# Recommender tower on 8 cores: all 12 whole tables split into high and low halves, gathered rows moved back in the order, one subtraction for most low halves, rounding six fills ahead

## The diff under test

Tables 0 to 2 are split like the other nine, so that all 12 go through ScalarE's rounding and VectorE's subtraction. ScalarE rounds tables 0 and 1 between its copies to `behind`, and the other tables up to six fills ahead instead of four. Tables 0, 1 and 11 keep two subtractions for their low halves, and the other tables have one for the whole. The gathered groups stand later in the order of the fills.

```diff
--- before.py
+++ after.py
@@ -49,11 +49,11 @@
 NPLACE = 2
 
 
-NATIVE = [0, 1, 2]
-SPLIT = [3, 4, 5, 6, 7, 8, 9, 10, 11]
-assert sorted(NATIVE + SPLIT) == list(range(NHOT))
+SPLIT = list(range(NHOT))
+
+FIRST_READ = [0, 1, 2]
 NHIGH, NLOW = 5, 4
-AHEAD = 4
+AHEAD = 6
 SPLIT_CH = max(NCH[t] for t in SPLIT)
 
 
@@ -100,8 +100,8 @@
 
 
 
-EARLY = [("O", 0), ("O", 1), ("T", 0, 0), ("O", 2), ("O", 3), ("T", 0, 1), ("O", 4), ("O", 5), ("T", 0, 2),
-         ("O", 6), ("T", 0, 3), ("O", 7), ("O", 8), ("T", 1, 0), ("O", 9), ("T", 1, 1), ("O", 10), ("O", 11)]
+EARLY = [("O", 0), ("O", 1), ("O", 2), ("T", 0, 0), ("O", 3), ("O", 4), ("T", 0, 1), ("O", 5), ("O", 6), ("O", 7),
+         ("T", 0, 2), ("O", 8), ("T", 0, 3), ("O", 9), ("T", 1, 0), ("O", 10), ("T", 1, 1), ("O", 11)]
 
 LATE = [("T", 1, 2), ("T", 1, 3)]
 FILLS = EARLY + LATE
@@ -191,9 +191,9 @@
         early_sb = sb("early_sb", [P, EARLY_WIDTH])
         ident_sb, dense_t = (early_sb[:, EARLY_PARTS[name]] for name in ("ident", "dense_t"))
 
-        spare = raw[:, 0:CH0[len(NATIVE)], :].rearrange("p c e -> p (c e)")
+        spare = raw[:, 0:CH0[len(FIRST_READ)], :].rearrange("p c e -> p (c e)")
         SPARE_PARTS, spare_width = laid_out(h1=NH1 * BLK, z=DENSE * BLK, h2=NH2 * BLK)
-        assert spare_width <= CH0[len(NATIVE)] * P and NATIVE == LAID[0:len(NATIVE)]
+        assert spare_width <= CH0[len(FIRST_READ)] * P and FIRST_READ == LAID[0:len(FIRST_READ)]
         h1, z, h2 = (spare[:, SPARE_PARTS[name]].rearrange("p (k b) -> p k b", b=BLK) for name in ("h1", "z", "h2"))
         weights_sb = sb("weights_sb", [P, WEIGHT_WIDTH])
         w2_sb, w3_sb, b1_sb, b2_sb = (weights_sb[:, WEIGHT_PARTS[name]] for name in ("w2", "w3", "b1", "b2"))
@@ -278,6 +278,14 @@
         def low_of(t):
             return tab_lo[SPLIT.index(t) % NLOW]
 
+        def low_parts(t):
+
+            half = NCH[t] // 2
+            return [(0, half), (half, NCH[t])] if t in (0, 1, NHOT - 1) else [(0, NCH[t])]
+
+        def lows_until(t):
+            return sum(len(low_parts(u)) for u in SPLIT if u <= t)
+
         def wait_buffer(engine, t, buffers):
 
             if SPLIT.index(t) >= buffers:
@@ -306,7 +314,7 @@
                 load_tables(n)
             sp.dma_start(weights_sb[:], d["weights"]).then_inc(weights_in, 16)
 
-            sp.wait_ge(table_lo, 2 * (SPLIT.index(W1_TABLES[-1]) + 1))
+            sp.wait_ge(table_lo, lows_until(W1_TABLES[-1]))
             sp.dma_start(w1_sb, d["w1"].rearrange("p (k h) -> p k h", h=H1)).then_inc(w1_in, 16)
 
             for s in range(NTILE):
@@ -409,11 +417,15 @@
                 nc.scalar.activation(h2[:, 0, cols(s)], second_bank(s, 0), ACT.Relu, bias=b2_sb[:, 0:1]
                                      ).then_inc(h2_by_scalar[s], 1)
 
+
+            rounded = 0
             for j in range(NPAIR_HOT):
                 keep_behind(j)
-
-
-            rounded = 0
+                if j > 0 and rounded < PAIR:
+                    make_high(rounded)
+                    rounded += 1
+
+
             for n in range(NEARLY):
                 while rounded < len(SPLIT) and FILL_OF[SPLIT[rounded]] - AHEAD <= n:
                     make_high(SPLIT[rounded])
@@ -466,8 +478,7 @@
             def make_low(t):
                 dve.wait_ge(table_hi, SPLIT.index(t) + 1)
                 wait_buffer(dve, t, NLOW)
-                half = NCH[t] // 2
-                for c in (slice(0, half), slice(half, NCH[t])):
+                for c in (slice(*part) for part in low_parts(t)):
                     nc.vector.tensor_tensor(low_of(t)[:, c, :], raw_of(t)[:, c, :],
                                             high_of(t)[:, c, :].bitcast(F32), ALU.subtract).then_inc(table_lo, 1)
 
@@ -479,8 +490,7 @@
             for j in range(NPAIR_HOT):
                 make_hot(j)
                 for t in pair_tables(j):
-                    if t in SPLIT:
-                        make_low(t)
+                    make_low(t)
 
             place_dots(0, 0)
             last = len(FILLS) - 1
@@ -518,24 +528,17 @@
                 if FILLS[n][0] == "O":
                     t = FILLS[n][1]
                     pe.wait_ge(hot_made, t // PAIR + 1)
-                    if t in NATIVE:
-                        pe.wait_ge(tables_in[LOAD_OF[t]], 16)
-                    else:
-                        pe.wait_ge(table_lo, 2 * SPLIT.index(t) + 1)
+                    lows = [first for first, _ in low_parts(t)]
                 else:
                     _, s, g = FILLS[n]
                     pe.wait_ge(early_in, 16)
                     pe.wait_ge(gathered[s][g], 16 * len(members(g)))
                 if n >= NZBANK:
                     pe.wait_ge(emptied, n - NZBANK + 1)
-                if FILLS[n][0] == "O" and t in NATIVE:
+                if FILLS[n][0] == "O":
                     for c in range(NCH[t]):
-                        last = nc.tensor.matmul(bank[:, 0:BLK], raw_of(t)[:, c, :], hot_chunk(t, c).bitcast(F32),
-                                                start=(c == 0), stop=(c == NCH[t] - 1))
-                elif FILLS[n][0] == "O":
-                    for c in range(NCH[t]):
-                        if c == NCH[t] // 2:
-                            pe.wait_ge(table_lo, 2 * SPLIT.index(t) + 2)
+                        if c in lows:
+                            pe.wait_ge(table_lo, lows_until(t) - len(lows) + lows.index(c) + 1)
                         nc.tensor.matmul(bank[:, 0:BLK], high_of(t)[:, c, :], hot_chunk(t, c),
                                          start=(c == 0), stop=False)
                         last = nc.tensor.matmul(bank[:, 0:BLK], low_of(t)[:, c, :], hot_chunk(t, c),
```

## What the kernel has to compute

```python
e = jnp.stack([tbl_0[ids[:, 0]], tbl_1[ids[:, 1]], ..., tbl_25[ids[:, 25]]], axis=1)   # (2048, 26, 128)

def _L0_rec_ref(sparse_x, dense_x):
    combined = jnp.concatenate([sparse_x, dense_x[:, None, :]], axis=1)
    interact = jnp.einsum('bfd,bgd->bfg', combined, combined)
    return interact[:, _TRIU_I, _TRIU_J]          # the 351 pairs above the diagonal

z = _L0_rec_ref(e, r_dense_x).reshape(2048, -1)
h = jnp.concatenate([z, r_dense_x], axis=1)
h = jnp.maximum(h @ W_top1 + b_top1, 0.0)         # 479 -> 512
h = jnp.maximum(h @ W_top2 + b_top2, 0.0)         # 512 -> 256
y = h @ W_top3                                    # 256 -> 1
```

## Where the time went without the edit

| what | value |
|---|---|
| time, median of 3 executions | 79.27 us (79.11 to 79.48) |
| the profiled execution's own time | 79.27 us |
| its span on the slowest core (core 3) | 77.1 us (all cores 75.2 to 77.1) |
| TensorE (PE) busy | 64.2 us, 83% |
| VectorE (DVE) busy | 45.4 us, 59% |
| ScalarE (ACT) busy | 38.6 us, 50% |
| GpSimd (POOL) busy | 38.2 us, 50% |
| chain that ended last | PE 77%, issue 7%, DVE 5%, DMA 4%, ACT 3% |

### Profiler output for the unedited kernel

One profiled execution on the slowest core, in us unless ns is written; L12 is line 12 of the kernel. 1 busy time (PEld: TensorE's weight loads), 2 busy tenths in 40 slices (PEclk: granted clock), 3 DMA queues, 4 the chain that ended last, 5 costly groups with the idle time before them and its releaser, 6 DMA issues.

```text
span 77.1 us, 1651 instructions; the slowest of 8 cores (75.2 to 77.1 us)
## 1 busy us (share of the span) xinstructions
PE 64.2 (83%) x644; PEld 58.4 (76%) x644; DVE 45.4 (59%) x126; ACT 38.6 (50%) x82; POOL 38.2 (50%) x56
## 2 busy tenths in 40 slices
PE   0019299999999999778998998859699999999990
PEld 0006077888889999677997897849499999999960
DVE  1064995060699799999999930009799971011130
ACT  3307700530693698993579631107999981110211
POOL 1037888877888887888888887720000000000000
PEclk9999999999999999999999999999999999999999
DMA  1799989999999999995111111210001000000000
GB/s 24 223 285 312 288 298 322 306 287 331 336 332 319 328 325 297 396 342 204 47 34 34 43 34 34 55 47 13 0 13 22 13 13 0 0 9 0 0 0 1
DMA packets 2840, 11.49 MB, mean 149 GB/s; under 512 B 1188, under 2 KB 1317, under 8 KB 2193
## 3 DMA queue, kind: packets, MB, share of 16 engines
q1 hardware_dynamic: 1882, 9.38, 37.9%
q0 software_dynamic: 896, 1.84, 8.6%
q10 hardware_dynamic: 55, 0.18, 1.0%
HBM read 11.29 MB, written 0.00 MB: 146 GB/s over the span
## 4 chain that ended last, share of the span: by engine, by line
PE 77%; issue 7%; DVE 5%; DMA 4%; ACT 3%
PE dots L533 18%; PE dots L539 12%; PE dots L541 11%; PE dots L552 11%; PE dots L563 9%; PE dots L545 5%; PE dots L571 5%; DMA ids_lim<-ids_cold 4%; DVE hot L461 4%; PE dots L561 3%; PE dots L566 2%; ACT embT L393 2%; PE dots L577 1%; PE dots L511 1%; ACT behind L382 1%
## 5 line engine op out<-in xcount | busy, mean ns | idle before, releaser
L349 POOL DMA_INDIRECT emb<-tbl,ids_ok x28 | 30.2, 1080 | 11.9 <-DVE ids_ok L447 4.6
L461 DVE TENSOR_SCALAR hot<-behind 128x512 fp32r<-128x512 f16 (+1 forms) x54 | 19.5, 433 | 5.0 <-PE dots L533 3.2
L539 PE MATMUL dots<-hot,tab_hi 128*128 128x256 f32 x82 | 20.6, 291 | 0.5 <-issue 0.5
L541 PE MATMUL dots<-hot,tab_lo 128*128 128x256 f32 x82 | 19.9, 282 | 0.0
L539 PEld LDWEIGHTS dots<-hot,tab_hi 128*128 128x128 f32 x82 | 15.6, 191 | 0.9 <-issue 0.9
L541 PEld LDWEIGHTS dots<-hot,tab_lo 128*128 128x128 f32 x82 | 15.7, 191 | 0.0
L533 PE MATMUL dots<-hot,raw 128*128 128x256 f32 x48 | 13.7, 452 | 1.5 <-DVE hot L461 1.5
L471 DVE TENSOR_TENSOR tab_lo<-raw,tab_hi 128x640 fp32r<-128x640 f32 (+1 forms) x18 | 12.6, 758 | 2.8 <-ACT tab_hi L388 2.8
L533 PEld LDWEIGHTS dots<-hot,raw 128*128 128x128 f32 x48 | 10.9, 232 | 4.0 <-DVE hot L461 2.0
L393 ACT COPY embT<-dots 128x256 f32<-128x256 f32 x12 | 7.6, 633 | 11.9 <-PE dots L541 5.5
L388 ACT CAST tab_hi<-raw 128x1280 fp32r<-128x1280 f32 (+1 forms) x9 | 10.8, 1200 | 5.2 <-DMA raw<-hot_tables 5.2
(11 more groups left out here) (31 smaller groups left out, 45.1 us busy)
## 6 DMA issues: line engine op xcount, KB each, us to landing
raw<-hot_tables SPq DMA_DIRECT2D x2, 1280.0 KB
raw<-hot_tables SPq DMA_DIRECT2D x1, 1664.0 KB
raw<-hot_tables SPq DMA_DIRECT2D x1, 1536.0 KB, 11.7
raw<-w SPq DMA_DIRECT2D x1, 1536.0 KB
raw<-hot_tables SPq DMA_DIRECT2D x2, 512.0 KB, 4.1
weights_sb<-weights SPq DMA_DIRECT2D x1, 516.0 KB
emb<-tbl,ids_ok POOLq DMA_INDIRECT x28
early_sb<-early SPq DMA_DIRECT2D x1, 192.0 KB
```

The source lines that it names most:

```text
L349: nc.gpsimd.indirect_dma_start(emb[s][:, n, :], None, cold_tables[n], bass.IndirectOffsetOnAxis(ids_ok[:, s, n:n + 1], 0),).then_inc(gathe ...
L461: last = nc.vector.tensor_scalar(hot[j % NPLACE][:, BLK * at:BLK * (at + len(ts))].rearrange("p (t b) -> p t b", b=BLK), behind[:, ts[0]:t ...
L539: nc.tensor.matmul(bank[:, 0:BLK], high_of(t)[:, c, :], hot_chunk(t, c), start=(c == 0), stop=False)
L541: last = nc.tensor.matmul(bank[:, 0:BLK], low_of(t)[:, c, :], hot_chunk(t, c), start=False, stop=(c == NCH[t] - 1))
```

## Measured

The edit cost 3.8% of the run time.

The changed kernel is slower: 82.24 us (the median of 82.08, 82.24 and 82.48) beside 79.27 us for the kernel before, a ratio of 1.0376 with a 95% interval of 1.0319 to 1.0433, that is about 3.0 us more. The forecast was 77.4 us. Executions in the chip's slower state are left out of these medians (83.42 and 83.58 us after, 80.33 us before), and the profiled execution, of 83.42 us with a span of 81.2 us on core 5, is one of them. TensorE's clock was low for part of its time on four cores, so rows of other cores are shown too.

The account below looks back on a forecast made before the run. The prediction took VectorE to bound the fills from 20 to 45 us, held back at the front. Front -1.9, saved subtractions -0.7 and end +0.7 gave -1.9 us, so 77.4 us, range 76.3 to 78.9.

Parts of the forecast that it names:

- the gathers taken as they were: GpSimd's gathers beside the fills: they issue until about 50.6 us and leave room for little more than 2 us.
- one subtraction instead of two: VectorE's low halves: an estimated 0.1 us saved seven times on the bound engine, 0.7 us in all.
- The gain at the front: Before pair 2 on VectorE: without the float32 fills of tables 0 and 1 it starts 1.9 us earlier, about 18.1.
- The price at the end: Table 10's fill waits for a whole low half, 0.75 us more than for the first part; counted as +0.7 us.
- The prediction's way to a slower kernel: ScalarE blocks on table 5's load, banks empty late, TensorE and VectorE stall, clock stays low longer: 79.9 us; slower 0.11.

## Looking back

### Why the prediction was wrong

**The main cause.** The change made GpSimd's gathers later, and the kernel could not take that. Most low halves are now one VectorE subtraction of 1.26 or 1.49 us instead of two of 0.7 or 0.8, and a gather that GpSimd begins during such an instruction does not proceed until it ends: one that began at 29.03 us, with VectorE's next instruction starting at 30.00, ended at 30.93, where an undisturbed gather takes 0.94. With the gathers of the second half of the samples replaced by plain copies, the changed kernel fell from 82.2 to 77.54 us and the kernel before from 79.3 to 78.02 us. So without those gathers the change takes 0.5 us off the time, and with them it adds 3.0 us.

Made alone in the kernel before, the whole-table subtraction slowed it from 79.3 to 81.1 us (ratio 1.0224). On the slowest core of that run a gather held for 2.23 us was followed by a wait of 2.58 us on TensorE. About 0.75 of these 1.8 us is not the gathers': it is table 10's fill, which must wait for a whole low half. With two subtractions for every table again, the changed kernel took 79.71 to 84.2 us, median 80.92.

The Trainium skill, GPSIMD Engine Reference, section 8 (Key points), states that GpSimd shares its SBUF interfaces with VectorE and contends with VectorE instructions that are in a two-port mode or have two SBUF inputs. The subtraction has two, and the traces agree: the longest gather took 1.91 us beside whole-table subtractions and 1.34 us beside halves on the same core number. But the comparisons that make `hot`, which have one input in SBUF, held gathers too; they last under 0.6 us, so each hold is short.

**The step that failed: the gathers taken as they were.** The prediction had read that gathers issue until about 50.6 us and took this, unchanged by the change, to leave room for about 2 us of gain. It counted one subtraction instead of two as 0.7 us saved on VectorE and put its effect on GpSimd at nothing. The 28 gathers of a core together took 29.9 to 30.7 us before, 31.5 to 32.2 us after the change, and 30.8 to 31.4 us in the changed kernel with two subtractions per table. The last one started at 50.8 to 52.3 us instead of 48.7 to 49.9. The room had been there: on cores 4 to 7 of the kernel before the last gather landed at 51.1 to 51.9 us, and TensorE took its group 1.0 to 1.6 us later. After the change it landed at 53.4 to 55.7 us on the four cores where the landing is recorded, and three of these waited 1.2 to 1.7 us for it.

**The moved group was given no price.** The prediction looked for a wait at the last gathers alone. In the changed kernel six of eight cores also stood 0.7 to 1.25 us ahead of the gathered group that now lies between tables 10 and 11.

**The gain at the front was mis-sized.** Pair 2 was to start at 18.1 us instead of 19.97, 1.9 us earlier. Over the eight cores it started at a median of 19.1 instead of 19.5, 0.4 us earlier. The two fills of tables 0 and 1 did become short (32 instructions from 10.67 to 16.2 us on core 5 instead of 9.81 to 19.86 on core 3 before), but VectorE now goes through the low halves of tables 2 and 3 first, and these wait for the load of tables 2 to 4. The prediction took that load at 14.4 us from the one core of the page; on the eight cores of the kernel before ScalarE began table 3's rounding, which follows that load, at 14.4 to 16.3 us, and 14.4 was the earliest of all. VectorE's stretch from the start of pair 2 to its last low half did shrink as forecast, from 25.2 to 24.5 us (between the medians of the cores).

**The price at the end was mis-sized the other way.** The prediction put it at 0.7 us, for a whole low half of table 10. With the gathers out of the way, the time from VectorE's last low half to the first dot product was 4.8 us with the change and 3.6 us without it, so 1.2 us. The four transposes of the moved group, 0.44 us, lie in it too, and the prediction had not counted them. The front, the saved subtractions and the end together (-0.4, -0.8, +1.2) come to nothing, near the 0.5 us that the two kernels without those gathers differ by. So even with gathers out of the way the forecast gain of 1.9 us was not there.

**TensorE's clock.** The prediction's way to a slower kernel had the clock low for longer at the front because ScalarE would stand at a load. ScalarE did stand at the load of table 5 (2.72 us on core 1), but with four fills ahead instead of six the time was 82.23 us, no different. The clock fell elsewhere, in the dot products of four cores. On core 1 TensorE was busy 0.41 of the 2 us in which it waited for the last gather, then got half its clock, and 128 dot-product instructions took 5.49 us instead of 3.94. The Trainium skill, TensorE: Matmul & The Clock Gate, Part 1, says that an idle array falls to 1.2 GHz and that activity brings 2.4 GHz back; the trace of core 1 agrees, with a granted clock of 0.5 after the wait and 1.0 again from 60.5 us, though core 3 kept 1.0 through a wait of 1.70 us. On cores 5 and 7, the slowest two, it did not fall behind a wait for the last gathers, but at 51.6 us on core 5, behind 1.71 us of standing ahead of the first dot product, and at 54.3 us on core 7, behind gaps of 0.22 to 0.53 us between the first 64. No view puts these waits down to another engine. With the second half's gathers replaced, and the same work on TensorE, those gaps and waits were gone and every core of the profiled execution kept 1.0. So it was not TensorE's smaller work that cost the clock.

**What stays open.** The gathers turn a gain of 0.5 us into a loss of 3.0. How these 3.5 us divide between later gathers, the earlier arrival of TensorE at them, the gaps between dot products and the lost clock was not separated. The plain copies also free VectorE and GpSimd from one another, so these 3.5 us are the cost of gathers as such. The gaps come with the gathers, but by what path is not known; they were there on three cores of the kernel before, and without the gathers that kernel was 1.2 us faster. With two subtractions per table in the changed kernel the time was anywhere from 79.71 us, with the full clock on all cores, to 84.2 us.

### What to carry to other kernels

Before a stage is made faster, look for the other stream that meets it, ask what the change does to that stream, and take its landing and not its issue as the time: where the two arrive together, a faster stage only turns into a wait, and on TensorE a wait can cost the clock as well. Merging VectorE instructions saved little on VectorE here (four half subtractions took 2.50 us, two whole ones 2.35) and can cost GpSimd up to the length of one instruction each time that it starts a gather. Read a time that carries the sum from all cores of the chip, since the page's core may be the earliest of them.

### What the hardware showed that was not expected

- A gather of GpSimd that starts during a VectorE instruction is held until that one instruction ends. In the changed kernel 64 of the 67 gathers that began inside a subtraction, and all 92 that began inside a comparison for `hot`, ended 0.82 to 0.88 us behind its end; the other three began within 0.01 us of the subtraction's start and took the usual 0.97 us. What it costs is thus set by the length of the instruction: the longest gather took 1.9 us beside subtractions of 1.26 and 1.49 us, and 1.34 to 1.48 us beside halves.
- The last gather's landing took 3.6 to 4.2 us from its start on cores 0, 1 and 3 of the changed kernel, and 2.4 to 2.5 us on core 2 and on cores 4 to 7 of the kernel before. On core 1, 15 of its 16 data packets began between 52.49 and 52.72 us and the last one only at 53.65; a 16 KB packet of the instruction queue had run from 52.47 to 53.67. On core 2 that packet began at 53.03, behind all data packets of the gather. Cores 0 and 3 show what core 1 shows. That the one packet holds up the other is inferred from these times, and no run tests it.
- The first 64 dot-product instructions, which have no wait inside them, took 2.1 us on every core when the second half's gathers were gone, 2.1 to 3.4 us in the kernel before, and up to 4.5 us on some cores of the changed kernel while gathers were still being issued (49.59 to 54.05 us on core 7, with gaps of 0.22 to 0.53 us that the profile calls issue). What causes these gaps was not tested.
